# A transformer block over sixteen images: the MLP's first product from f16 parts, and z's low halves moved from GpSimd to VectorE

### What does this kernel compute?

```python
def _L0_conv_ref(x, t, actions, K_W, K_b, Q_W, Q_b, V_W, V_b, O_W, O_b, norm_w, norm_b, ln2_w, ln2_b, W1, b1, W2, b2):
    B, C, H, W = x.shape
    x_tok = jnp.transpose(x.reshape(B, C, H * W), (0, 2, 1))
    res = layernorm(x_tok, norm_w, norm_b)
    q = jnp.einsum('bsc,hcd->bshd', res, Q_W) + Q_b          # 8 heads of 32
    k = jnp.einsum('bsc,hcd->bshd', res, K_W) + K_b
    v = jnp.einsum('bsc,hcd->bshd', res, V_W) + V_b
    scale = 1.0 / jnp.sqrt(jnp.float32(C))
    qk = jnp.einsum('bshd,bthd->bhst', q, k) * scale
    attn = jax.nn.softmax(qk, axis=-1)
    o = jnp.einsum('bhst,bthd->bshd', attn, v)
    o = jnp.einsum('bshd,hdc->bsc', o, O_W) + O_b
    o = o + x_tok
    m = layernorm(o, ln2_w, ln2_b)
    m = jax.nn.gelu(m @ W1.T + b1, approximate=False) @ W2.T + b2
    out = m + o
    return jnp.transpose(out, (0, 2, 1)).reshape(B, C, H, W)
```

### What does the change do?

W1's weights (transposed, times ln2_w, now also times 16) are kept as f16 high and low parts, and z2, the normalised input of the MLP, is split likewise: ScalarE writes the high half, VectorE the low half, into the memory of z2 itself, while the normalised f32 values go to `hidden`. A W1 product is then six f16 matmuls of 512 columns in place of two f32 ones, and `to_hidden` divides by 16 as it adds the bias. The low half of z1 (Q, K and V's input) is subtracted by VectorE in slots 12 and 14, and no longer by GpSimd in slots 11 and 12. GpSimd adds seven tiles in the second unit, as in the others, so SUM1 takes one tile less. The second launch of maxima of slot 18 goes to slot 16.

```diff
--- before.py
+++ after.py
@@ -35,7 +35,7 @@
 AUX = 2
 PV_LAG = 2
 EXP_TABLES = "natural_log_exp_and_others"
-POOL_TILES = (7, 6, 7, 7)
+POOL_TILES = (7, 7, 7, 7)
 
 
 SCHEDULE = {
@@ -46,18 +46,19 @@
     30: ["W2_2", "NM0"], 31: ["W2_3"],
 }
 
-TWO_LAUNCHES = (0, 2, 5, 7, 8, 13, 18, 21, 24, 27, 29)
-FIRST_TWO_LAUNCHES = (0, 2, 4, 5, 7, 8, 9, 10, 13, 18, 21, 24, 27, 29)
+TWO_LAUNCHES = (0, 2, 5, 7, 8, 13, 16, 21, 24, 27, 29)
+FIRST_TWO_LAUNCHES = (0, 2, 4, 5, 7, 8, 9, 10, 13, 16, 21, 24, 27, 29)
 SECOND_AT_END = set(TWO_LAUNCHES)
 
-AFTER_EXP = {11: ["z_hi0"], 13: ["z_hi1"], 5: ["square1_0"], 6: ["square1_1"], 12: ["square2_0"], 14: ["square2_1"]}
+AFTER_EXP = {11: ["z_hi0"], 13: ["z_hi1"], 5: ["square1_0"], 6: ["square1_1"], 12: ["square2_0"], 14: ["square2_1"], 18: ["z2_hi0"], 20: ["z2_hi1"]}
 READ_AFTER = {"QK5": 2, "QK6": 3}
 PAIR_SUMS = {0: [("mean", 1, 0), ("mean", 1, 1)],
              8: [("square", 1, 0), ("square", 1, 1), ("mean", 2, 0), ("mean", 2, 1)],
              12: [("square", 2, 0)], 16: [("square", 2, 1)]}
 NORMALISE = {11: (1, 0), 12: (1, 1), 17: (2, 0), 19: (2, 1)}
 NORMALISE_FIRST = {11}
-Z_LO = {11: 0, 12: 1}
+Z_LO = {12: 0, 14: 1}
+Z2_LO = {18: 0, 20: 1}
 GELU = {23}
 DVE_HI = {3, 4}
 JOINS = {13: 1, 30: 0}
@@ -196,7 +197,8 @@
 
 
         w_parts = {n: [sb(f"w{n}_{p}", [P, KB, C], F16) for p in ("hi", "lo")] for n in "qkv"}
-        wo, w1t, w2t = (sb(n, [P, KB, C]) for n in ("wo", "w1t", "w2t"))
+        wo, w2t = (sb(n, [P, KB, C]) for n in ("wo", "w2t"))
+        w1_parts = [sb(f"w1_{p}", [P, KB, C], F16) for p in ("hi", "lo")]
 
         nw, nb, lw, lb = (sb(n, [P, KB]) for n in ("nw", "nb", "lw", "lb"))
         bq, bk, bv, bo, bb1, bb2 = (sb(n, [P, KB]) for n in ("bq", "bk", "bv", "bo", "bb1", "bb2"))
@@ -269,6 +271,9 @@
         z1_ready = sem("z1_ready")
         hi_ready = sem("hi_ready")
         gelu_ready = sem("gelu_ready")
+        z2_hi_ready = sem("z2_hi_ready")
+        z2_ready = sem("z2_ready")
+        w1_ready = sem("w1_ready")
         last_loaded = sem("last_loaded")
         last_gelu = sem("last_gelu")
 
@@ -293,6 +298,8 @@
 
         w_scaled = [y[:, 0, 0:HALF], y[:, 0, HALF:T], y[:, 1, 0:HALF]]
         w_scaled = [w.rearrange("p (k c) -> p k c", k=KB) for w in w_scaled]
+        w1t = w_scaled[1]
+        z2_parts = z2[:].bitcast(F16).rearrange("p k (h q t) -> p k h q t", h=HALVES, q=2)
         fills = [(mean_ones[:], 1.0 / C), (sum_ones[:], 1.0), (eps[:], LN_EPS), (ident[:], 0.0)]
         N_CONSTS = len(fills) + 1
 
@@ -485,8 +492,6 @@
 
             def step(b):
                 for s in range(SLOTS):
-                    if s in Z_LO and has(b, "ln1"):
-                        z_lo(b, Z_LO[s])
                     for kind, which, h in PAIR_SUMS.get(s, []):
                         if has(b, LAYERNORM_PART[which]):
                             add_pair(pool, nc.gpsimd.tensor_tensor, b, kind, which, h)
@@ -536,6 +541,10 @@
             def z_hi(b, h):
                 wait_used(act, aux(b, f"VAR1_{h}"))
                 nc.scalar.activation(z1[0][:, :, half[h]], x1[:, :, half[h]], ACT.Copy).then_inc(z_hi_ready, 1)
+
+            def z2_hi(b, h):
+                wait_used(act, aux(b, f"VAR2_{h}"))
+                nc.scalar.activation(z2_parts[:, :, h, 0, :], hidden[:, :, half[h]], ACT.Copy).then_inc(z2_hi_ready, 1)
 
             def qk_hi(n, par, i, made):
                 g, which, h = i // 4, i % 2, i // 2 % 2
@@ -576,8 +585,8 @@
                     for h in range(HALVES):
                         z_hi(-1, h)
             act.wait_ge(weights_turned, 1)
-            for m, w in enumerate((w1t, w2t)):
-                last = nc.scalar.activation(w[:].rearrange("p k c -> p (k c)"), scores_q[:, m, :], ACT.Copy)
+            for m, w in enumerate((w1t, w2t[:])):
+                last = nc.scalar.activation(w.rearrange("p k c -> p (k c)"), scores_q[:, m, :], ACT.Copy)
             last.then_inc(turned_copied, 1)
 
             def exponential(b, s, j):
@@ -617,6 +626,9 @@
                 if what.startswith("z_hi"):
                     if has(b, "ln1"):
                         z_hi(b, int(what[-1]))
+                elif what.startswith("z2_hi"):
+                    if has(b, "mlp"):
+                        z2_hi(b, int(what[-1]))
                 elif has(b, LAYERNORM_PART[int(what[-3])]):
                     square_half(b, int(what[-3]), int(what[-1]))
 
@@ -647,6 +659,8 @@
                 square_half(B, 2, h)
             for h in range(HALVES):
                 inverse_deviation(B, 2, h)
+            for h in range(HALVES):
+                z2_hi(B, h)
             nc.scalar.activation(nb[:, 0:1], eps[:, 0:1], ACT.Gelu)
             for h in range(HALVES):
                 wait_used(act, *[aux(B, f"W1_{2 * h + k}") for k in range(KB)])
@@ -665,10 +679,24 @@
             def normalise(b, which, h):
                 var = aux(b, f"VAR{which}_{h}")
                 dve.wait_ge(rstd_ready, norms(b, which, h))
-                xc = x1 if which == 1 else z2
+                xc, out = (x1, x1) if which == 1 else (z2, hidden)
                 for k in range(KB):
-                    last = nc.vector.tensor_tensor(xc[:, k, half[h]], xc[:, k, half[h]], aux_ps[:, var[0], :], ALU.mult)
+                    last = nc.vector.tensor_tensor(out[:, k, half[h]], xc[:, k, half[h]], aux_ps[:, var[0], :], ALU.mult)
                 last.then_inc(aux_used[var[0]], 1)
+
+            def z2_lo(b, h):
+                dve.wait_ge(z2_hi_ready, HALVES * (b - 1) + h + 1)
+                for k in range(KB):
+                    last = nc.vector.tensor_tensor(z2_parts[:, k, h, 1, :], hidden[:, k, half[h]],
+                                                   z2_parts[:, k, h, 0, :], ALU.subtract)
+                last.then_inc(z2_ready, 1)
+
+            def z_lo(b, h):
+                dve.wait_ge(z_hi_ready, HALVES * (b + 2) + h + 1)
+                for k in range(KB):
+                    last = nc.vector.tensor_tensor(z1[1][:, k, half[h]], x1[:, k, half[h]], z1[0][:, k, half[h]],
+                                                   ALU.subtract)
+                last.then_inc(z1_ready, 1)
 
             def qk_lo(n, par, i, made, hi_too):
                 g, which, h = i // 4, i % 2, i // 2 % 2
@@ -721,7 +749,8 @@
             def to_hidden(i, made):
                 k, h = i % 2, i // 2
                 wait_product(dve, made)
-                nc.vector.tensor_scalar(hidden[:, k, half[h]], aux_ps[:, made[0], :], bb1[:, k:k + 1], None, ALU.add
+                nc.vector.tensor_scalar(hidden[:, k, half[h]], aux_ps[:, made[0], :], 1.0 / W_SCALE, bb1[:, k:k + 1],
+                                        ALU.mult, ALU.add
                                         ).then_inc(aux_used[made[0]], 1)
 
             def read_aux(task, b, par=0):
@@ -766,11 +795,15 @@
                         add_tile(dve, nc.vector.tensor_tensor, b, unit_of(s), s % KT - 1)
                     if s in NORMALISE and s not in NORMALISE_FIRST and has(b, LAYERNORM_PART[NORMALISE[s][0]]):
                         normalise(b, *NORMALISE[s])
+                    if s in Z_LO and has(b, "ln1"):
+                        z_lo(b, Z_LO[s])
                     u = (unit_of(s) - 1) % UNITS
                     if s % KT == 1 and has(b, "attend" if s > 1 else "tail"):
                         copy_pv(b - 1 if s == 1 else b, u)
                     if s % KT == 2 and has(b, "attend" if s > 2 else "tail"):
                         divide(b, b - 1 if s == 2 else b, u)
+                    if s in Z2_LO and has(b, "mlp"):
+                        z2_lo(b, Z2_LO[s])
                     for n, i in launches[1:]:
                         take_max(n, i)
                     for task in names:
@@ -821,7 +854,12 @@
                 last = nc.vector.tensor_tensor(bias[:], scores_q[:, BANKS_Q - 1, KB * m:KB * m + KB], bias[:], ALU.add)
             last.then_inc(others_ready, 1)
             for k in range(KB):
-                nc.vector.tensor_scalar(w1t[:, k, :], w1t[:, k, :], lw[:, k:k + 1], None, ALU.mult)
+                last = nc.vector.tensor_scalar(w1t[:, k, :], w1t[:, k, :], lw[:, k:k + 1], W_SCALE, ALU.mult, ALU.mult)
+            last.then_inc(w1_ready, 1)
+            dve.wait_ge(w1_ready, 1)
+            nc.vector.tensor_copy(w1_parts[0][:], w1t).then_inc(w1_ready, 1)
+            dve.wait_ge(w1_ready, 2)
+            nc.vector.tensor_tensor(w1_parts[1][:], w1t, w1_parts[0][:], ALU.subtract).then_inc(w1_ready, 1)
 
             step(0, 0)
             for b in range(1, B):
@@ -832,6 +870,8 @@
                 read_aux(task, B)
             for h in range(HALVES):
                 normalise(B, 2, h)
+            for h in range(HALVES):
+                z2_lo(B, h)
             for task in TAIL[TAIL.index("W1_0"):]:
                 read_aux(task, B)
 
@@ -902,8 +942,14 @@
                     wait_used(pe, aux(b, "SUM3"))
                     last = yield from product(dst, wo, i % 2, attended, i // 2)
```

(10 more changed lines are left out.)

### What did one profiled run look like?

One profiled execution on the slowest core, in us unless ns is written; L12 is line 12 of the kernel. 1 busy time (PEld: TensorE's weight loads), 2 busy tenths in 40 slices (PEclk: granted clock), 3 DMA queues, 4 the chain that ended last, 5 costly groups with the idle time before them and its releaser, 6 DMA issues.

```text
span 2287.6 us, 32502 instructions
## 1 busy us (share of the span) xinstructions
PE 2166.3 (95%) x12240; PEld 732.6 (32%) x12240; DVE 1715.4 (75%) x1516; ACT 1533.9 (67%) x2619; POOL 1843.4 (81%) x552
## 2 busy tenths in 40 slices
PE   6788999999999999999999999999999999998988
PEld 3322333333333333323333333333333333332222
DVE  6777777777777777777777777777777777776745
ACT  3466776767677676766767677676766767666663
POOL 3578979989897998979889897998989799787820
PEclk8799999999999999999999999999999999999999
DMA  4101112111111211111121111211111120111100
GB/s 107 32 22 45 38 38 65 47 55 30 38 56 47 65 42 45 44 38 56 47 64 30 43 42 47 65 47 51 34 38 56 47 65 20 46 47 37 56 1 37
DMA packets 66009, 104.64 MB, mean 46 GB/s; under 512 B 23872, under 2 KB 24640, under 8 KB 65856
## 3 DMA queue, kind: packets, MB, share of 16 engines
q1 hardware_dynamic: 65856, 102.57, 15.9%
HBM read 35.14 MB, written 16.78 MB: 23 GB/s over the span
## 4 chain that ended last, share of the span: by engine, by line
PE 75%; ACT 10%; DVE 10%; issue 4%; POOL 1%; SPq 0%; DMA 0%; ACTq 0%; DVEq 0%; POOLq 0%
PE scores_pv L842 34%; PE aux_ps L842 32%; PE scores_q L842 9%; DVE maxima L689 6%; ACT expo L594 4%; ACT pair_sum L513 1%; ACT hidden L599 1%; DVE x L670 1%; ACT L639 1%; ACT L599 1%; DVE z L661 1%; POOL exp_sum L379 1%; ACT hidden L506 1%; DVE y L718 1%; DVE attended L713 0%
## 5 line engine op out<-in xcount | busy, mean ns | idle before, releaser
L594 ACT ACTIVATE expo<-scores_pv 128x512 f32<-128x512 f32 x2048 | 1150.3, 597 | 510.9 <-PE scores_pv L842 498.3
L689 DVE TENSOR_REDUCE maxima<-scores_q 128x3 f32<-128x1536 f32 (+1 forms) x677 | 1180.4, 1744 | 335.7 <-PE scores_q L842 332.8
L379 POOL TENSOR_TENSOR exp_sum<-exp_sum,expo 128x2048 f32<-128x2048 f32 x294 | 1332.5, 4532 | 39.1 <-ACT expo L594 1.7
L842 PE MATMUL scores_pv<-q_stack,k_stack 97*128 97x512 f16 x2048 | 701.4, 385 | 41.0 <-ACT expo L594 33.0
L842 PE MATMUL scores_pv<-expo,v_tok 128*32 128x512 f32 x4096 | 547.0, 606 | 0.0
L379 POOL TENSOR_TENSOR exp_sum<-expo 128x2048 f32<-128x2048 f32 x62 | 281.2, 4536 | 250.8 <-PE aux_ps L842 238.1
L842 PEld LDWEIGHTS scores_pv<-q_stack,k_stack 97*128 97x128 f16 x2048 | 186.3, 97 | 662.2 <-ACT expo L594 491.6
L842 PE MATMUL scores_q<-k_hi,q_hi 32*128 32x512 f16 x2015 | 266.6, 386 | 42.4 <-DVE maxima L689 40.7
L842 PEld LDWEIGHTS scores_q<-k_hi,q_hi 32*128 32x128 f16 x2015 | 68.6, 91 | 392.1 <-issue 351.5
L842 PE MATMUL aux_ps<-pair_sum,mean_ones 128*128 128x256 f32 x496 | 144.2, 398 | 16.7 <-DVE x L670 7.1
L842 PE MATMUL aux_ps<-attended,wo 128*128 128x512 f32 x256 | 133.2, 605 | 2.2 <-DVE attended L713 2.2
(11 more groups left out here) (105 smaller groups left out, 1869.0 us busy)
## 6 DMA issues: line engine op xcount, KB each, us to landing
x<-in_x_dram SPq DMA_DIRECT2D x16, 1024.0 KB, 5.0
q_stack<-q_hi SPq DMA_DIRECT2D x256, 64.0 KB, 2.0
k_stack<-k_hi SPq DMA_DIRECT2D x256, 64.0 KB, 2.0
y<-in_x_dram SPq DMA_DIRECT2D x15, 1024.0 KB, 5.0
out_dram<-y SPq DMA_DIRECT2D x30, 512.0 KB, 2.8
k_stack<-k_lo SPq DMA_DIRECT2D x128, 64.0 KB, 2.0
q_stack<-q_lo SPq DMA_DIRECT2D x128, 64.0 KB, 2.0
x<-in_x_dram SPq DMA_DIRECT2D x2, 512.0 KB, 4.2
```

The lines of the kernel that those rows point to most:

```text
L379: add(exp_sum[:], first, expo[:, t % RING], ALU.add).then_inc(tiles_added, 1)
L594: nc.scalar.activation(expo[:, s % RING, j, :], scores_t[:, (COL_TILES * s + j) % BANKS_T, :], ACT.Exp, scale=SCALE).then_inc(exp_ready, 1)
L689: nc.vector.tensor_reduce(maxima[:, of[0]:of[-1] + 1], banks[:, 0:len(of), :], AX.X, ALU.max).then_inc(max_ready, 1)
L842: return nc.tensor.matmul(dst, lhs, rhs, start=start, stop=stop, skip_group_check=True)
```

### What were the times without the change?

| | before |
|---|---|
| median of 3 runs | 2292.08 us (2289.74 to 2293.25) |
| profiled execution, its own time | 2289.65 us |
| its span | 2287.6 us |
| busy: TensorE matmuls | 2166.3 us (95%) |
| busy: VectorE | 1715.4 us (75%) |
| busy: ScalarE | 1533.9 us (67%) |
| busy: GpSimd | 1843.4 us (81%) |
| chain that ended last | TensorE 75%, ScalarE 10%, VectorE 10%, issue 4% |
| TensorE waits: exponentials (scores_pv); maxima (scores_q) | 33.0 us; 40.7 us |
| GpSimd: one tile added to exp_sum; one subtraction for z_lo | 4.53 us (294 of them); 1.18 us (64 of them) |
| GpSimd waits for TensorE before a unit's first tile | 238.1 us in 60 units |
| granted TensorE clock | 0.986 |

### What happened to the run time?

New time over old: 1.1192, so slower.

The changed kernel takes 2566.19 us (median of 4 runs, 2558.14 to 2573.12) against 2292.66 us measured beside it: 1.1192 times the time before, 95% interval 1.1152 to 1.1232. It is 12% slower, where 0.8% faster was forecast.

A forecast was written before the change was run, and what follows sets the result against it. TensorE was taken to set the pace where the change acts. 2292 - 41 (TensorE work saved) + 16 x 1.3 (waits) + 4 (once) gave about 2276, taken as 2274 us because waits may hide; range 2257 to 2291.

The forecast's parts named there:

- the price of the eight subtractions: VectorE's added low-half subtractions, eight an image, were priced at about 0.68 us each, 5.4 us an image.
- half a microsecond of waits: In slots 11 to 14, two z_lo of 1.36 us delay maxima TensorE waits for: perhaps 0.5 us an image.
- A VectorE share of 80%: VectorE's busy share was to rise from about 75% to 80% with the added subtractions.
- a level GpSimd: GpSimd swaps four z_lo at 1.18 us for one tile of 4.53 us and stays level; SUM1 should not wait.
- the 1.7 us an image: MLP's first product on TensorE: each falls from 1.72 to 1.30 us, so four an image save 1.7 us.
- SUM1: TensorE's sum of the second unit, one tile less: 2.71 us becomes 1.85 us, 0.86 us saved an image.
- the other terms: Beside the subtractions: 2.6 us an image saved on TensorE, 0.8 us lost to slot 18's z2 copy, 4 us once.
- the prediction's terms for these: W1's f16 products save 1.7 us an image; slot 18's z2 copy costs 0.8; weight preparation and tail 4 us once.
- The counter-case: VectorE falls behind from slot 11 to 20, ScalarE in slot 18: 3 us an image, 2300 us; slower had chance 0.09.

### Why was the prediction wrong?

**The main cause: a price read in a quiet moment.** The step that failed is the price of the eight subtractions that VectorE makes for each image. The prediction gave each 0.68 us, 5.4 us of VectorE's time an image, and for TensorE half a microsecond of waits. They took 2.7 to 2.9 us on average, about 22 us an image, because both their inputs lie in SBUF and GpSimd's tile additions, 4.5 us each and back to back, were reading SBUF meanwhile. With one input taken from PSUM instead, by operations of the same size and number that do not compute the low halves and stand a little earlier in the same slots, they took 0.686 us and the kernel 2296.3 us in place of 2566.2 us. With the subtractions unchanged and GpSimd's additions cut to 4 of 2048 columns, they took 0.684 us for z2, 0.933 us for z1, and the kernel 2276.9 us in its one run. So neither the f16 output nor VectorE's load, but the meeting of the two engines made them slow.

**The trace before had the warning.** The price came from the row of wq_lo, the low half of one weight matrix, made once at the start. The next instruction on VectorE was its twin, and GpSimd had just begun:

```profile
19.86 3.24 POOL L472 TENSOR_TENSOR z_lo<-x,z_hi 128x512 f16<-128x512 f32 x2 [7.07 <-ACT z_hi L538]
```

```profile
19.85 0.68 DVE L794 TENSOR_TENSOR wq_lo<-y,wq_hi 128x512 f16<-128x512 f32 x1
20.45 1.64 DVE L794 TENSOR_TENSOR wk_lo<-y,wk_hi 128x512 f16<-128x512 f32 x1
```

These are the timelines of GpSimd and of VectorE in the kernel before. The same operation on the same shape takes 0.68 us when it starts with GpSimd's first and 1.64 us when it starts inside one. GpSimd's first of the two ends at 21.54 us, and the twin 0.55 us after it. VectorE's many other operations of 0.68 us on this shape (centring, normalising, the quotient) have one input in PSUM, and none of them showed the effect. The Trainium skill, page "SBUF — State Buffer", section "Who interferes with whom", separates the two kinds in the same way: with at most one SBUF input there is no contention outside the two-port modes.

**A VectorE share of 80% and a level GpSimd were forecast; both nearly came, the first by luck.** VectorE ended at 79%, but with 321 us more work and not 87 us, and of a longer span; GpSimd at 1880 us of busy time against 1843 us. What mattered was when the two ran: the change moved work off GpSimd onto the engine that GpSimd blocks, and filled the freed time with one more blocking addition in each image.

**The waits and the clock.** The prediction allowed half a microsecond an image for late maxima. In fact W1's and Q's products, and all of TensorE's work behind them, waited for the subtractions themselves, 178.3 us in all. Behind such waits TensorE ran on at half its clock: after one of 5.75 us matmuls of 512 columns started 0.43 us apart instead of 0.22 us, at a granted clock of 0.50, which is 1.2 GHz in place of 2.4 GHz. The Trainium skill, page "TensorE: Matmul & The Clock Gate", section "Wait — 56ns, not 53.3ns?", gives 426.7 and 215.7 ns for these two levels, and the trace agrees. Against the run with the PSUM input the whole change has a span longer by 274.7 us. Of it, 174.3 us are TensorE's waits for the low halves (178.3 against 4.0), and 101.1 us are its matmuls' longer busy time (2240.2 against 2139.1), which account for all of it. That the clock fell because of the waits, and not because of the f16 product, is shown by the runs without the waits: the mean clock was 0.985 with the product and the eight operations with a PSUM input, and 0.988 with the product and no operation for the low halves, against 0.932 in the whole change.

**What was right.** The f16 product is shorter by the 1.7 us an image that the rows gave: 1.79 us in the run that kept it without the subtractions. SUM1, TensorE's sum of the second unit's exponentials, fell from 2.71 to 1.85 us with one tile less, as here in the chain of the changed kernel:

```profile
1397.61 1.85 PE aux_ps L882 x16
```

**A smaller miss behind the large one.** With GpSimd's additions all but gone and VectorE's subtractions where the change put them, the kernel took 2276.9 us, 3 us more than the forecast 2274. That does not make the other terms right, as the run takes most of GpSimd's work away too. With GpSimd at work and PSUM as the second input, the kernel took 2296.3 us. There TensorE waits 63.7 us for maxima, against 40.7 us before, with the operations ahead of the slot's maxima. With the f16 product and ScalarE's copies alone it took 2286.0 us, a gain of 7.6 us, where the prediction's terms for these (1.7 less 0.8 us an image, less 4 us once) come to about 10 us. The trace of that run shows 0.55 us gained in each image and not 0.9: 1.79 us saved at the product, 1.14 us lost ahead of slot 16, where the second launch of maxima now stands, a move that the prediction had not priced, and 0.1 us lost around the copy of z2. How the 22 us between 2296.3 and 2274 divide between that launch, VectorE's added work and ScalarE's copies stays open.

**The counter-case was named too small.** The prediction's strongest way to the other side, that VectorE falls behind from slot 11 to slot 20, was the right place, but at 3 us an image and 2300 us. The step from one image to the next grew by 18 us (on average over eleven images from 136.1 to 154.2 us), although 2.6 us of TensorE's work had been taken out of it. The counter-case kept the quiet price.

### What carries over to other kernels?

Before work moves to VectorE, look where its inputs lie: with both in SBUF, its time depends on what GpSimd reads at that moment, and a price may be taken only from a row that ran beside the same GpSimd work. If two rows of the same operation differ, explain the longer one before using the shorter. A wait of several microseconds on TensorE is to be priced with the slower matmuls behind it: here 174 us of waits brought 101 us more.

### What did the runs show of the hardware?

A VectorE subtraction of 128x512 elements with two SBUF inputs took 0.68 us alone and up to 5.0 us beside GpSimd's additions; all 105 that took more than 0.75 us ended 0.55 us after an operation of GpSimd. GpSimd paid little: its additions took 4.579 us on average against 4.532 us, and its pair sums of the MLP's layernorm 1.66 us against 1.28 us. With the additions back to back, a second subtraction started 0.33 us behind the next addition and lost a whole one again. One input in PSUM was enough to avoid all of it (0.686 us beside the same additions).
